# A language-model tower on one core: expert dots put between the small steps of the norms, the mixing product a turn earlier, row scalings dealt out anew

## The chip, the cores and the metric

One core of a Trainium2 chip. The metric is the device time of one execution in microseconds; less is better. The kernel is fp32 throughout.

## What is computed

Two layers on 16 sequences of 512 tokens with 128 features. Layer 0 takes embeddings of the tokens, runs four recurrent threads and four windowed attentions beside them, mixes the threads, and adds a feed-forward part that picks experts by product keys. Layer 1 is full attention, then attention over the 16 best keys. Only layer 0 is touched. Its core, cut:

```python
def step(h, xt):                                  # 4 threads k, 16 sequences b
    gh = einsum('kij,kbj->kbi', whh, h) + bhh[:, None, :]
    r = sigmoid(xr + hr); z = sigmoid(xz + hz); n = tanh(xn + r * hn)
    h = (1.0 - z) * n + z * h
attn = softmax(q k^T / sqrt(D) + window mask)     # 5 to 8 tokens back
beat = einsum('kij,kbtj->kbti', w_beat, concat([gru_out, attn_out]))
thr = layer_norm(beat + x[None], norm_g, norm_b)
out = layer_norm(einsum('ij,btj->bti', w_mix, merged) + x, bn_g, bn_b)
...
s, idx = top_k(sub_scores, 8)                     # per head, two key halves
best_s, best_pos = top_k(all_scores, 8)           # 8 heads x 8 = 64 experts a token
x = einsum('nd,nhkd->nhk', q_tok, w_down[indices])
vals = gelu(x) * softmax(best_s)
out = einsum('nhk,nhkd->nd', vals, w_up[indices])
```

## The kernel before

`layer0` is the first stage, `layer1` the second. The first stage goes through the tokens in 64 tiles of 8 time steps by 16 sequences, 128 rows. Each engine runs its own program of rounds, `round_` (one for PE, ACT, DVE, POOL and SP each), and the order of the calls in it, written out by hand, is the order of the work; engines meet at semaphores only. Round n does, for several tiles at once:

- `gru_step`, steps 0 to 7 of tile n: PE multiplies (`gru_step`, then `gate_inputs` for the step to come), ACT takes the tanh of the two gates (`gru_gates`, L684), DVE forms the candidate (L905 to L907), ACT its tanh (`gru_new`, L689), DVE the new h (L910, L911), PE turns it (`gru_turn`, L495), ACT copies it back (`gru_keep`, L694). This chain is recurrent from step to step and round to round.
- The attention window of tile n (`window_queries`, `window_scores`, `window_mask`, `window_exp`, `window_inv`, `window_probs`, `window_turn`, `window_rows`).
- For tile n - 1: `beat` (PE), `norm_threads` (DVE), `scale_thr` (ACT), `turn_thr` (PE, then ACT's four copies at L707), `mix` (PE, L523 and L525), `norm_mixture` (DVE, L936 on), `turn_q`, `key_queries`, `key_products`, and the first two `key_tops`.
- For tile n - 2: the other two `key_tops`, `best_pairs`, `expert_rows`, `expert_probs`, and the record (`mid`) that SP stores.
- For tile n + 1: embedding, `make_x` (DVE), `turn_x` (PE L467), `keep_rows` (ACT).
- Expert work, in rounds 4 to 67, for the tiles of the first half: `now` is a half tile (32 of its 64 experts a token) that the round works on, in two groups e = 0 and 1 of 16 rows; `before` is the half of the round before. POOL gathers the rows (`gather`), DVE takes the product with the down row (`down`, L1015, here called a dot: one instruction and a short read of its sum), then the polynomial of the GELU (`gelu_in_`), ACT the tanh (`gelu`), DVE the weight (`weigh`), ACT scales the up row by it (`scale_up`, L760, 16 a group), PE adds the 16 rows of a group into bank S[0] with 32 passes (`add_up`, L591), DVE adds the bank to the tile (`add_half`).

`norm_threads` and `norm_mixture` get 1/sqrt of the variance by a seed and three Newton steps (`rsqrt`, L99 to L129): a chain of instructions on 1 to 5 numbers a row, each needing the one before. The class `Steps` keeps this in order:

```python
def then(self, ins):
    ins.then_inc(self.sem, 1)
    self.n += 1
    self.eng.wait_ge(self.sem, self.n)
```

Before the change the dots are dealt over the recurrent steps by a table `DOTS`: of group 0 five each around steps 0 and 1 and six around step 2, of group 1 three each around steps 4 and 5 and ten around step 6, one of each set inside the step, between DVE's two halves of it. PE does group 0's sums of the round before after `window_queries`, group 1's after the turn of x and q, ahead of the turn of step 4. The rounds 8 to 59 are a loop of four rounds a pass.

## Time and profile before

| | |
|---|---|
| median of 3 runs | 8264.01 us (8253.27 to 8264.97) |
| the profiled execution | 8257.04 us |
| its span | 8254.9 us |
| PE busy | 6775.9 us (82%) |
| DVE busy | 6342.3 us (77%) |
| ACT busy | 3796.4 us (46%) |
| POOL busy | 4204.0 us (51%) |
| mean granted clock of TensorE | 0.855 |

The page splits the span in 40 slices; the first stage fills the first 19 or so. A timeline row gives start and length in us, engine, line of the code, operation, output and inputs, and in brackets how long the engine stood idle just before and for whom.
### The profile page before, as it was taken

To read this page: it belongs to the slowest core of one execution; us is meant where nothing else is said; L and a number is where in the kernel's file an instruction comes from. 1 tells how busy PE (TensorE), PEld (TensorE's weight loads), DVE (VectorE), ACT (ScalarE), POOL (GpSimd) and SP (SyncE) were. 2 spreads that over 40 slices of the span, in tenths; PEclk is the share of its full clock that TensorE was granted. 3 is DMA by queue.
4 is the path that set the end of the run, shared out by engine and by line. 5 is a ranking of instruction groups with operands and counts; after the bars stand their busy time and mean duration, and the time that the engine had idled before them with its cause. 6 is when DMAs were issued, how large, how long until landed. Compare 5 with 4: busy or idle time off the path is not lost.

```text
span 8254.9 us, 146597 instructions
## 1 busy us (share of the span) xinstructions
PE 6775.9 (82%) x43408; PEld 4572.8 (55%) x43408; DVE 6342.3 (77%) x27797; ACT 3796.4 (46%) x11186; POOL 4204.0 (51%) x4365
## 2 busy tenths in 40 slices
PE   7888787888878788886248888888888888998999
PEld 3444444444444444444226666666666666666676
DVE  5878787887878787886235888788888888888886
ACT  3444444444444444443224555455555554555452
POOL 1555555555555555556677655555555556555000
PEclk9989999998999899997568888888888888888895
DMA  1222222222222222223333322222222222222000
GB/s 48 82 77 81 79 81 78 80 79 74 80 79 81 78 80 79 75 82 93 105 105 103 90 69 69 70 74 79 74 67 68 71 72 81 72 67 66 4 3 2
DMA packets 255364, 597.82 MB, mean 72 GB/s; under 512 B 73512, under 2 KB 120748, under 8 KB 254384
## 3 DMA queue, kind: packets, MB, share of 16 engines
q0 software_dynamic: 198656, 541.33, 22.5%
q1 hardware_dynamic: 55856, 46.42, 1.8%
q8 instruction: 377, 6.18, 0.3%
q14 instruction: 475, 3.89, 0.1%
HBM read 568.59 MB, written 18.87 MB: 71 GB/s over the span
## 4 chain that ended last, share of the span: by engine, by line
PE 26%; DVE 11%; issue 7%; POOL 4%; ACT 4%; DVEq 0%; DMA 0%; SPq 0%; ACTq 0%; POOLq 0%
PE U L1585 4%; PE SA L1490 4%; PE FO L1558 4%; POOL rows L1418 4%; PE AO L1499 3%; PE FT L1513 2%; ACT rows L1682 2%; PE AT L1513 2%; DVE rows L1854 2%; PE R L1447 2%; DVE f_s L1801 2%; DVE top_b L1808 1%; DVE f_s L1809 1%; PE SF L1546 1%; DVE a_nmax L1790 1%
## 5 line engine op out<-in xcount | busy, mean ns | idle before, releaser
L434 POOL DMA_INDIRECT rows<-experts_dram,fm_of x2048 | 1971.7, 963 | 1102.6 <-issue 606.8
L1418 POOL DMA_INDIRECT rows<-experts_dram,fm x2048 | 1977.4, 966 | 1010.5 <-issue 590.0
L1641 ACT ACTIVATE a_p<-SA,a_nmax 128x512 f32<-128x512 f32 x512 | 352.2, 688 | 1181.7 <-DVE a_nmax L1790 1181.6
L1854 DVE CUSTOM_DVE_ANT_0 rows<-rows,fm 128x128 f32<-128x128 f32 x2048 | 595.4, 346 | 293.6 <-DMA rows<-experts_dram,fm 282.1
L1490 PE MATMUL SA<-k_t_seq,q_t_seq 64*128 64x512 f32 x1024 | 696.3, 766 | 150.0 <-ACT a_p L1641 139.4
L1796 DVE MAX8 top_a<-SF 128x8 f32<-128x512 f32 x512 | 357.5, 698 | 567.2 <-PE SF L1546 516.1
L1499 PEld LDWEIGHTS AO<-v_a_seq,a_pt 128*128 128x128 f32 x4096 | 600.0, 218 | 240.1 <-issue 137.2
L1546 PE MATMUL SF<-k_f_seq,q_f_seq 64*128 64x512 f32 x1024 | 724.8, 795 | 0.6 <-ACT f_e L1657 0.5
L760 ACT ACTIVATE rows<-rows,val 128x128 f32<-128x128 f32 x2048 | 694.6, 402 | 44.7 <-DVE val L1030 44.7
L1585 PE MATMUL U<-rows,ident 128*128 128x128 f32 x4096 | 523.6, 290 | 190.8 <-ACT rows L1682 190.8
L689 ACT ACTIVATE nn<-np 128x128 f32<-128x128 f32 x512 | 158.4, 309 | 1128.6 <-DVE np L906 1128.6
L591 PE MATMUL S<-rows,ident 128*128 128x128 f32 x4096 | 606.1, 319 | 61.6 <-DVE fm_of L1038 31.4
L1585 PEld LDWEIGHTS U<-rows,ident 128*128 128x128 f32 x4096 | 521.1, 208 | 238.1 <-issue 238.1
L1558 PEld LDWEIGHTS FO<-v_f_seq,f_pt 128*128 128x128 f32 x4096 | 616.0, 230 | 42.9 <-issue 39.7
L1558 PE MATMUL FO<-v_f_seq,f_pt 128*128 128x17 f32 x4096 | 634.3, 290 | 2.0 <-ACT f_pt L1663 2.0
L591 PEld LDWEIGHTS S<-rows,ident 128*128 128x128 f32 x4096 | 600.7, 237 | 63.6 <-DVE fm_of L1038 31.9
L1682 ACT ACTIVATE rows<-rows,val 128x128 f32<-128x128 f32 x2048 | 623.0, 393 | 19.0 <-DVE val L1874 18.9
L1499 PE MATMUL AO<-v_a_seq,a_pt 128*128 128x64 f32 x4096 | 602.9, 298 | 30.6 <-ACT a_pt L1647 30.5
L487 PE MATMUL G<-w_hh,h_t_of 128*16 128x384 f32 x4096 | 473.1, 537 | 154.3 <-ACT h_t_of L694 112.7
L1015 DVE CUSTOM_DVE_ANT_0 rows<-rows,fm_of 128x128 f32<-128x128 f32 x2048 | 518.1, 287 | 98.2 <-DMA rows<-experts_dram,fm_of 56.0
L475 PE MATMUL G<-gate_bias,bias_rows 128*32 128x512 f32 x4096 | 572.7, 633 | 0.4 <-ACT x_t L679 0.4
L1647 ACT COPY a_pt<-AT 128x512 f32<-128x512 f32 x512 | 297.1, 580 | 574.9 <-PE AT L1513 574.7
(243 smaller groups left out, 14302.6 us busy)
## 6 DMA issues: line engine op xcount, KB each, us to landing
rows<-experts_dram,fm_of POOLq DMA_INDIRECT x2048
rows<-experts_dram,fm POOLq DMA_INDIRECT x2048
mid<-rec_of SPq DMA_DIRECT2D x64, 192.0 KB, 2.1
fm_of<-mid SPq DMA_DIRECT2D x32, 192.0 KB
pe_rows<-pe_dram SPq DMA_DIRECT2D x64, 64.0 KB, 1.7
fm<-mid SPq DMA_DIRECT2D x32, 128.0 KB
out<-h_mid_seq SPq DMA_DIRECT2D x64, 64.0 KB
hidden<-fm_of SPq DMA_DIRECT2D x32, 64.0 KB
```

Source lines behind the costliest of these rows:

```text
L434: pool.indirect_dma_start(out=rows[:, j, :], out_offset=None, in_=d["experts"], in_offset=bass.IndirectOffsetOnAxis(ap=idx_of(fm[mp])[:, j ...
L475: pe.matmul(g[k * QUAD:(k + 1) * QUAD, :], bias_rows[:, k, :], gate_bias[:, :], start=True, stop=False, skip_group_check=True)
L591: x = pe.matmul(S[0][:, 0:P], ident[:, :], rows[:, g * GS + j, P:2 * P], start=(e == 0 and j == 0), stop=(e == 1 and j == GS - 1))
L760: nc.scalar.activation(row, row, ACT.Copy, scale=val[:, g * GS + j:g * GS + j + 1]).then_inc(up_scaled, 1)
L1418: pool.indirect_dma_start(out=rows[:, j, :], out_offset=None, in_=d["experts"], in_offset=bass.IndirectOffsetOnAxis(ap=fm[:, q, P + j:P + ...
L1490: pe.matmul(SA[:, :], q_t[par][half, h // 2, c * P:(c + 1) * P], k_t[par][half, h // 2, :], start=True, stop=True).then_inc(a_scores, 1)
L1499: m = pe.matmul(AO[:, h * DH:(h + 1) * DH], a_pt[:, u % 2, j, :], v_a[par][:, j, h * DH:(h + 1) * DH], start=(h == 0 and j == 0), stop=(j ...
L1546: pe.matmul(SF[:, :], q_f[par][half, c * P:(c + 1) * P], k_f[par][half, h % PARTS, :], start=True, stop=True).then_inc(f_scores, 1)
L1558: m = pe.matmul(FO[:, h * (HD + 1):(h + 1) * (HD + 1)], f_pt[:, u % 2, j, :], v_f[par][:, j, h, :], start=(n == 0 and j == 0), stop=(j == ...
L1585: m = pe.matmul(U[:, 0:P], ident[:, :], rows[:, g * GS + j, P:2 * P], start=(j == 0), stop=(j == GS - 1))
L1682: nc.scalar.activation(row, row, ACT.Copy, scale=val[:, j:j + 1]).then_inc(up_scaled, 1)
L1854: own.mark(V.tensor_tensor_reduce(row, row, fm[:, q, 0:P], 1.0, 0.0, ALU.mult, ALU.add, xd[:, j:j + 1]))
```

## The change

Every engine's instructions stay the same but for their order.

- `then` takes `between`, which may issue one dot; the wait that follows then lets that one instruction pass (`self.n - apart`). The chains of both norms get it: up to 12 dots of group 0 in `norm_threads`, all 16 of group 1 in `norm_mixture`. `DOTS` and the dots inside the recurrent steps go; what a chain has no room for stands ahead of it or behind it.
- DVE: `gelu_in_` and `weigh` of group 0 stand before step 3, those of group 1 around `best_pairs` in the same round (its weighing was in the next round), `add_half` before the mixture's norm.
- PE: `mix` ahead of the turn of step 3. Group 1's sums of the round before go after `window_scores`, ahead of the turn of step 2. Group 0's are done in the round itself, ahead of the turn of step 7.
- ACT: 16 scalings of group 0 from behind step 3's candidate to step 6; of group 1 eight at the end of the round and eight at the start of the next; `scale_thr` in two pieces; `turn_thr` and the GELU's tanh ahead of the gates of step 3.

```diff
+    def then(self, ins, between=None):
         ins.then_inc(self.sem, 1)
         self.n += 1
-        self.eng.wait_ge(self.sem, self.n)
+        apart = between() if between else 0
+        self.eng.wait_ge(self.sem, self.n - apart)
...
@@ PE round_
-                if before:
-                    add_up(*before, 0)
                 if gru:
                     gru_turn(n, 1)
                     gru_step(n, 2, par)
                     window_scores(n)
+                if before:
+                    add_up(*before, 1)
+                if gru:
                     gru_turn(n, 2)
                 if mixing:
                     turn_thr(n - 1)
                 if gru:
                     gru_step(n, 3, par)
-                    gru_turn(n, 3)
                 if mixing:
                     mix(n - 1, odd)
                 if gru:
+                    gru_turn(n, 3)
                     gru_step(n, 4, par)
                 if inputs:
                     turn_x(n + 1, (r + 1) % 4)
                 if mixing:
                     turn_q(n - 1, odd)
-                if before:
-                    add_up(*before, 1)
...
                 if inputs:
                     gate_inputs(n + 1, 0, odd)
+                if now:
+                    add_up(*now, 0)
                 if gru:
                     gru_turn(n, 7)
...
@@ ACT round_
                     gru_gates(n, 2)
-                second(5, 6)
+                if mixing:
+                    scale_thr(n - 1, range(0, 2))
                 if gru:
                     gru_new(n, 2)
                 if mixing:
-                    scale_thr(n - 1)
+                    scale_thr(n - 1, range(2, K))
                 if gru:
                     gru_keep(n, 2, par)
-                second(6, 8)
+                if mixing:
+                    turn_thr(n - 1)
+                if now:
+                    gelu(now[0], 2 * now[2])
                 if gru:
                     gru_gates(n, 3)
                     gru_new(n, 3)
-                if now:
-                    gelu(now[0], 2 * now[2])
-                if mixing:
-                    turn_thr(n - 1)
+                first(0, 2)
...
                 if gru:
                     gru_keep(n, 4, par)
+                if now:
+                    gelu(now[0], 2 * now[2] + 1)
+                if gru:
                     window_probs(n)
                 if inputs:
                     keep_rows(n + 1, odd)
-                first(0, 2)
+                first(3, 7)
                 if gru:
                     gru_gates(n, 5)
...
                 if mixing:
                     key_queries(n - 1)
+                first(10, 12)
                 if gru:
                     window_turn(n)
                     gru_gates(n, 6)
...
                     gru_keep(n, 6, par)
                     window_rows(n)
-                first(8, 11)
+                first(15, GS)
+                third(0, 3)
                 if gru:
                     gru_gates(n, 7)
...
@@ DVE norm_mixture
-                own.then(V.bn_stats(stats_m[:, :], mixture))
-                own.then(V.bn_aggr(mv_m[:, :], stats_m[:, :]))
-                rsqrt(nc, own, rstd_m[:, :], mv_m[:, 1:2], nt, 1, LN_EPS)
+                own.then(V.bn_stats(stats_m[:, :], mixture), between)
+                own.then(V.bn_aggr(mv_m[:, :], stats_m[:, :]), between)
+                rsqrt(nc, own, rstd_m[:, :], mv_m[:, 1:2], nt, 1, LN_EPS, between)
...
@@ DVE round_
+                if gru:
+                    gru_step(n, 0)
+                rest(0, 2)
                 if topk:
                     key_tops(n - 2, 2)
                     key_tops(n - 2, 3)
-                if before:
-                    weigh(before[0], 2 * before[2] + 1, before[1])
-                step(1)
+                if gru:
+                    gru_step(n, 1)
                 if mixing:
-                    norm_threads(n - 1, inputs)
+                    norm_threads(n - 1, inputs, lambda: dot(0))
...
+                rest(0)
+                if gru:
+                    gru_step(n, 2)
+                if now:
+                    gelu_in_(m, 2 * half)
...
                     window_mask(n, par)
-                step(3)
                 if now:
-                    gelu_in_(m, 2 * half)
+                    weigh(m, 2 * half, mp)
+                if gru:
+                    gru_step(n, 3)
+                if before:
+                    add_half(*before)
                 if mixing:
-                    norm_mixture(n - 1, odd)
+                    norm_mixture(n - 1, odd, lambda: dot(1))
+                rest(1)
                 if inputs:
                     make_x(n + 1, (r + 1) % 4)
-                if now:
-                    weigh(m, 2 * half, mp)
                 if gru:
                     window_inv(n)
-                step(4)
+                    gru_step(n, 4)
+                if now:
+                    gelu_in_(m, 2 * half + 1)
                 if topk:
                     best_pairs(n - 2)
-                step(5)
-                if before:
-                    add_half(*before)
+                if now:
+                    weigh(m, 2 * half + 1, mp)
```

The same in the instructions as each engine gets them, at three places (line numbers of the changed kernel are one or more higher). First PE around the mixing product, from the turn of step 3 to the sums of the second group; before:

```order
L495 MATMUL G<-ident,h_rows 128x128
L523 MATMUL S<-ident,x_t 128x128
L525 MATMUL S<-w_mix,thr_t 128x128 x4
L487 MATMUL G<-w_hh,h_t_of 16x384 x4
L475 MATMUL G<-gate_bias,bias_rows 32x512 x4
L478 MATMUL G<-w_ih,x_t 32x384 x4
L464 REGISTER_ALU
L467 MATMUL S<-ident,x_tok_of 128x128
L561 MATMUL S<-ident,rec_of 128x128
L590 REGISTER_ALU
L591 MATMUL S<-rows,ident 128x128 x4
```

and now, from the gate inputs of step 4:

```order
L479 MATMUL G<-w_ih,x_t 32x384 x4
L524 MATMUL S<-ident,x_t 128x128
L526 MATMUL S<-w_mix,thr_t 128x128 x4
L495 REGISTER_ALU
L496 MATMUL G<-ident,h_rows 128x128
L488 MATMUL G<-w_hh,h_t_of 16x384 x4
L476 MATMUL G<-gate_bias,bias_rows 32x512 x4
L479 MATMUL G<-w_ih,x_t 32x384 x4
L465 REGISTER_ALU
L468 MATMUL S<-ident,x_tok_of 128x128
L562 MATMUL S<-ident,rec_of 128x128
L495 REGISTER_ALU
```

The mixing product (`w_mix`) has moved ahead of the turn of h, and behind the turns of x (`x_tok_of`) and q (`rec_of`) the next turn of h follows at once, not the sums (`rows`).

Second PE at the end of a round, from the product of step 7 on; before:

```order
L487 MATMUL G<-w_hh,h_t_of 16x384 x4
L575 REGISTER_ALU
L579 MATMUL S<-keys,qh_t 128x256 x2
L475 MATMUL G<-gate_bias,bias_rows 32x512 x4
L478 MATMUL G<-w_ih,x_t 32x384 x4
L494 REGISTER_ALU
L495 MATMUL G<-ident,h_rows 128x128
```

and now:

```order
L488 MATMUL G<-w_hh,h_t_of 16x384 x4
L576 REGISTER_ALU
L580 MATMUL S<-keys,qh_t 128x256 x2
L476 MATMUL G<-gate_bias,bias_rows 32x512 x4
L479 MATMUL G<-w_ih,x_t 32x384 x4
L588 ISA
L591 ISA
L592 MATMUL S<-rows,ident 128x128 x4
```

Sums of the first group, four quads of which the first is shown, now stand ahead of the turn of step 7 (`G<-ident,h_rows`).

Third DVE at the start of the mixture's norm; before:

```order
L936 BN_STATS stats_m<-S 128x6
L937 BN_AGGR mv_m<-stats_m 128x2
L104 TENSOR_SCALAR nt<-mv_m 128x1
L105 TENSOR_SCALAR nt<-nt 128x1
L106 TENSOR_SCALAR rstd_m<-nt 128x1
L108 TENSOR_SCALAR nt<-nt 128x1
```

and now, from `add_half` on:

```order
L1051 TENSOR_TENSOR fm_of<-fm_of,S 128x128
L949 BN_STATS stats_m<-S 128x6
L1028 ISA rows,xd<-rows,fm_of 128x128
L1028 ISA xd 128x1
L950 BN_AGGR mv_m<-stats_m 128x2
L1028 ISA rows,xd<-rows,fm_of 128x128
L1028 ISA xd 128x1
L105 TENSOR_SCALAR nt<-mv_m 128x1
L1028 ISA rows,xd<-rows,fm_of 128x128
L1028 ISA xd 128x1
L106 TENSOR_SCALAR nt<-nt 128x1
L1028 ISA rows,xd<-rows,fm_of 128x128
```

Behind each small operation stands a dot (`ISA rows,xd`) with the read of its sum (`ISA xd`).

## Rows read from the trace of the kernel before

**Rows 1.** busy time by stretch, step 0 of round 5 to 63
```profile
275.50:3753.80 3478.30, 2817.14 (x20765) 1679.42 (x20765) 2802.35 (x14965) 1576.79 (x5452) 1854.19 (x1973) 0.91 0.27 79
```

**Rows 2.** waits, 400 to 3700 us; who, for whom: total us, times, longest
```profile
PE S L467 <- DVE x_tok_of L881: 277.5, 55, 5.9
DVE stats_m L936 <- PE S L525: 217.6, 55, 4.2
...
DVE rows L1015 <- remote: 38.3, 12, 3.3
```

**Rows 3.** timeline of DVE: steps 0, 3 to 7 and the next 0
```profile
2013.34 0.28 DVE L905 SCALAR_TENSOR_TENSOR np<-rz,G 128x128 f32<-128x128 f32 x1
...
2031.39 0.28 DVE L905 SCALAR_TENSOR_TENSOR np<-rz,G 128x128 f32<-128x128 f32 x1
...
2037.71 0.30 DVE L936 BATCH_NORM_STATS2 stats_m<-S 128x6 f32<-128x128 f32 x1 [4.23 <-PE S L525]
...
2046.56 0.28 DVE L905 SCALAR_TENSOR_TENSOR np<-rz,G 128x128 f32<-128x128 f32 x1
...
2055.98 0.29 DVE L905 SCALAR_TENSOR_TENSOR np<-rz,G 128x128 f32<-128x128 f32 x1 [3.71 <-ACT rz L684]
...
2062.95 0.28 DVE L905 SCALAR_TENSOR_TENSOR np<-rz,G 128x128 f32<-128x128 f32 x1
...
2066.97 0.29 DVE L905 SCALAR_TENSOR_TENSOR np<-rz,G 128x128 f32<-128x128 f32 x1 [0.73 <-ACT rz L684]
...
2073.81 0.28 DVE L905 SCALAR_TENSOR_TENSOR np<-rz,G 128x128 f32<-128x128 f32 x1
```

**Rows 4.** timeline of PE, the same round: both sums, step 2, window's scores
```profile
2019.47 3.74 PE L591 MATMUL S<-rows,ident 128*128 128x128 f32 x32
...
2023.62 0.84 PE L487 MATMUL G<-w_hh,h_t_of 128*16 128x384 f32 x8 [0.30 <-ACT h_t_of L694]
...
2025.89 1.99 PE L541 MATMUL S<-x_t,q_t 128*128 128x256 f32 x8
...
2046.51 6.42 PE L591 MATMUL S<-rows,ident 128*128 128x128 f32 x32
```

**Rows 5.** timeline of DVE, end of the threads' norm and two dots behind it
```profile
2025.88 0.17 DVE L121 SCALAR_TENSOR_TENSOR rstd<-nt,rstd 128x5 f32<-128x5 f32 x1
2026.09 0.16 DVE L930 SCALAR_TENSOR_TENSOR shift<-mv,rstd 128x4 f32<-128x4 f32 x1
2026.16 0.28 DVE L1015 CUSTOM_DVE_ANT_0 rows<-rows,fm_of 128x128 f32<-128x128 f32 x1
...
2026.37 0.29 DVE L1015 CUSTOM_DVE_ANT_0 rows<-rows,fm_of 128x128 f32<-128x128 f32 x1
```

**Rows 6.** timeline of ACT, same round: threads' copies, step 5's h, step 6's gates
```profile
2033.64 1.49 ACT L707 ACTIVATE thr_t<-S,norm_b,norm_g 128x128 f32<-128x128 f32 x4
...
2058.69 0.21 ACT L694 COPY h_t_of<-G 128x64 f32<-128x64 f32 x1 [1.03 <-PE G L495]
...
2061.75 0.48 ACT L684 ACTIVATE rz<-G 128x256 f32<-128x256 f32 x1
```

**Rows 7.** timeline of PE, round 3, without expert work
```profile
185.57 1.06 PE L525 MATMUL S<-w_mix,thr_t 128*128 128x128 f32 x8
...
194.81 0.48 PE L467 MATMUL S<-ident,x_tok_of 128*128 128x128 f32 x1 [5.91 <-DVE x_tok_of L881]
...
197.16 1.48 PE L487 MATMUL G<-w_hh,h_t_of 128*16 128x384 f32 x8 [0.30 <-ACT h_t_of L694]
...
204.57 0.27 PE L495 MATMUL G<-ident,h_rows 128*128 128x128 f32 x1
```

**Rows 8.** busy time by stretch, behind the gap of round 3
```profile
200.00:202.00 2.00, 2.00 (x14) 0.64 (x7) 1.72 (x8) 0.46 (x2) 1.70 (x2) 0.50 0.11 33
```

**Rows 9.** timeline of POOL: last gather of a round; first of the end
```profile
2076.99 0.95 POOL L434 DMA_INDIRECT rows<-experts_dram,fm_of  x1 [0.30 <-issue]
...
3821.21 0.95 POOL L434 DMA_INDIRECT rows<-experts_dram,fm_of  x1 [9.30 <-PE S L591]
```

133 lines of the change are left out of this document (66 added, 67 removed).

## The prediction

> **What bounds the kernel now.** I read the busy time by stage first, then the longest waits of the first stage, then one of its rounds engine by engine. The first stage runs 64 tiles as rounds; from step 0 of round 5 to step 0 of round 63, 58 rounds take 3478.3 us, 59.97 us each, and in them PE and DVE are each busy 81%, ACT 45%, POOL 53% [rows 1]. No engine is full, so the order of the waits decides. Three waits come back nearly every round: PE for the next tile's x from DVE, DVE for the mixing product from PE, and DVE 3.3 us in 12 rounds at the loop's branch [rows 2]. The branch alone puts 3.1 us on 12 rounds; without it a round is 59.3 us.
>
> DVE's own clock of a round is the start of the eight recurrent steps [rows 3]: 0, (6.7, 13.3), 18.05, 33.22, 42.64, 49.61, 53.63 and 60.47 us, where the next begins. (This round is 1.1 us above the mean of the undisturbed ones, since TensorE's clock came back late in it.) The reader is to see two holes: 4.23 us before the mixture's statistics, and 3.71 us before step 5. The second has its cause on PE: as soon as x and q are turned, PE does 32 product passes of row sums, which took 6.42 us, against 3.74 us for the same 32 earlier in the round [rows 4]: after its idle time TensorE works mostly at the lower of its two clocks, 1.2 GHz of 2.4. Only then does it turn step 4's h.
>
> **The change part by part.** Offsets are from step 0; a "dot" is one expert row's product on DVE.
>
> *Dots in the gaps.* In a dependent chain of small operations the next starts 0.21 us after the last; a dot that waits for nothing starts 0.07 us after a small operation and holds DVE 0.21 us [rows 5]. So a dot put into a gap costs 0.07 + 0.21 - 0.21, some 0.08 us, where a dot by itself costs 0.21. That is my value; its bounds are 0, and 0.21 if it hides nothing. 12 go into the threads' norm, 16 into the mixture's, 4 stay by themselves. Against this, six dots stood inside the recurrent steps, in the wait for the second tanh, at no cost; that cover is lost. 26 x 0.21 = 5.5 us of dots becomes 28 x 0.08 + 4 x 0.21 = 3.1 us: 2.4 us of DVE's work, not the 5 us that 28 hidden dots suggest.
> The Trainium skill, VectorE: DVE Perf Modes, section "The DRAIN you can't avoid", says the opposite of such a saving: the next operation does not start until the pipe is empty, leaving semaphores out changes nothing, and only fewer operations help. By it a gap would hide nothing, and the sum would be that of rival 1. In rows 5 the dot starts 0.09 us before the 0.16 us operation ahead of it ends, so I go by the row.
>
> *Step 0 to step 3: 18.05 becomes 19.8.* DVE loses 13 paid dots (2.73) and the old second weighing (0.29), gains 12 gaps (0.96), 4 dots (0.85) and the first half's GELU polynomial (0.57): 17.4. At the round's start PE now comes from its sums and still owes a key product and the beat's products before it turns step 0, so step 1 waits some 0.7 us: 18.1. PE turns step 1 at 8.6, starts step 2 at 9.2 and then needs 2.3 for it with its gate inputs (start to start), 1.9 for the window's scores and 3.6 for the moved sums [rows 4], so it turns step 2 at 17.0 and the threads by 17.8; ACT takes 1.5 for four copies [rows 6] and only then the tanh, which is there at 19.5. DVE's weighing ahead of step 3 waits 1.3 for it and takes 0.3. So this part gets longer by 1.75.
>
> *Step 3 to step 4: 15.17 becomes 11.4.* The mixing product now stands ahead of the turn of step 3, and PE comes to it from unbroken work. In round 3, which has no expert work, its eight passes took 1.06 us at the full clock [rows 7]. It is ready at 21.2, DVE's step 3 and add_half end at 21.5: the 4.23 goes whole. Also gone are the polynomial (0.57), the weighing (0.29) and a dot (0.21); added are add_half (0.2) and 16 gaps (1.28): 15.17 - 4.23 - 1.07 + 1.48 = 11.35.
>
> *Step 4 to step 5: 9.42 becomes 6.1.* The sums no longer stand ahead of the turn: minus 3.71, minus two dots (0.42), plus second polynomial and weighing (0.86): 6.15. ACT's path (turn of h 33.5, normalising the window 1.6, four scalings 1.2, gates) ends at 37.0, DVE is free at 37.2; they are level.
>
> *Step 5 to step 6: 6.97 becomes 8.0.* PE idles from 24.5 until x at 31.15, 6.7 us, so its clock falls as before, and now the small work stands behind the gap, not the sums. Round 3 shows just this: x turned at 194.81, step 5's block at the granted clock 0.50, the turn of step 5 at 204.57, 9.76 us later [rows 7, 8]. That gives 40.9; copy of h 0.3; then ACT takes 3.06 until the gates [rows 6], plus 0.6 for two scalings now put in between, plus 0.4 to DVE: step 6 at 45.3, where DVE is free at 42.9. DVE loses 2.4 us here, about what the gaps gave it.
>
> *Step 6 to 7, and to the next step 0.* 4.02 becomes 4.6 (PE's window rows end late, one more scaling), and 6.84 becomes 7.0: the sums of the first half, 3.6 us, now stand between step 7's product and its turn, and DVE covers all but 1.4 us of that with the key maxima.
>
> *POOL and SP.* A round's second gather was issued until 2076.99, 3.2 us into the round that uses it [rows 9]; its first dot is wanted at 21.5 instead of 33. It hangs on ACT's copy of the embedding, which comes earlier; 15 us stay. The first gather's buffer comes free at 54.9 instead of 70; POOL has other gathers until 58. SP's stores and the load of the next records stand where they stood, and their tile is added to earlier. All at nothing, covered by POOL's idle time (47%). At the end that cover is gone: from 3821.21 POOL gathers six groups without a break [rows 9], starting 67.4 us after step 0 of round 63; that becomes some 55: minus 12.
>
> **The sum.** 19.8 + 11.4 + 6.1 + 8.0 + 4.6 + 7.0 = 56.9 us a round against 59.3: 2.4 us, in 60 rounds 144. At the loop's branch PE is now on the path with its own refetch, some 0.7 us worse, 12 times: plus 8. The end: minus 12. The second stage is untouched. The profiled execution took 8257.0 (span 8254.9); minus 148 gives 8109. The median of the runs shown is 7 above it: **8116 us**.
>
> **Rivals.**
> 1. *The gaps hide nothing.* Each costs 0.13 us more. The 12 in the threads' norm stay behind PE's 17.0; the 16 in the mixture's are on the path: 2.1 us, a round of 59.0, 8264 - 18 + 8 - 12 = 8242 us. Against it speak rows 5; for it, that no row shows a dot between two operations that depend on each other, with a wait that passes over it. The rule of the Trainium skill above is this case.
> 2. *Slower: TensorE's clock stays low longer.* Before, 32 dense passes followed the gap and brought the clock back. Now a lone turn, a wait and step 5's block follow. If the clock only returns behind step 6's block, key queries, window turn and step 6's block at half rate put 5.3 us on the path (3.0 + 2.3): 62.2 a round, 8264 + 60 x 2.9 - 4, about 8434 us. It decides from 2.4 us a round. Against it: in round 3 the clock was back 7 us after x, at the end of step 5's block. For it: three such rounds are few. The Trainium skill, TensorE: Matmul & The Clock Gate, Part 1, says that the slow state is the default and that activity releases it, which leaves this open.
> 3. *No change that can be measured.* Rival 1 together with a clock that on average returns 0.4 us later than in round 3: 59.4 a round, 8264 + 6 - 4 = 8266 us, within 0.2% of now (some 16 us, about what a measurement can tell from no change).
>
> **Chances and range.** The forecast 0.73, rival 1 alone 0.12, rival 3 0.07, rival 2 0.06, anything else slower 0.02. Faster by over 0.2% is the first two, 0.85; within 0.2%, 0.07; slower, 0.08. The forecast's own range: without the wait ahead of step 3 a round is 1.2 us shorter, about 8040; with a clock 0.7 us later and the level paths of steps 4 and 5 missing each other by 0.5 us, 8190. To reach 8 in 10 with some margin the range takes in rival 1: 8040 to 8245.
>
> **What would show it.** Right: a round of some 57 us; no wait of DVE for the mixing product; PE's wait for x still 6 to 7 us and the granted clock 0.5 behind it; a wait of 2 to 3 us before step 6; a small operation and the dot behind it at a pitch near 0.29 us; last expert dot of the first stage some 150 us earlier. Wrong: a pitch of 0.41 (rival 1); granted clock 0.5 beyond step 6 (rival 2); a DMA wait at the first dot of the mixture's norm, which I price at nothing; or DVE waiting for ACT in more steps than 3 and 6, which would mean that the new order of the scalings is worse than I read it.

## The result, and the profile after it

| | before | after |
|---|---|---|
| median of 3 runs | 8264.01 us | 8017.69 us (8004.87 to 8021.81) |
| span of the profiled execution | 8254.9 us | 8003.1 us |
| PE, DVE busy | 82%, 77% | 83%, 77% |
| mean granted clock | 0.855 | 0.858 |

The ratio is 0.9702, with a 95% interval of 0.9680 to 0.9724: faster by 3.0%. I had forecast 8116 us and a range from 8040 to 8245; the kernel is 22 us below that range. The span fell by 251.8 us where I had 148.

The busy time by stretch of the kernel after, in four stretches (first the 58 rounds from step 0 of round 5 to step 0 of round 63, then what stands ahead of them, then from there to the last expert dot of the first stage, and the second stage):

```profile
265.59:3528.45 3262.86, 2687.59 (x20768) 1546.38 (x20764) 2651.15 (x14965) 1595.26 (x5453) 1848.70 (x1973) 0.92 0.29 84
0.00:265.59 265.59, 195.64 (x1482) 95.61 (x1486) 175.22 (x830) 93.97 (x312) 72.22 (x87) 0.93 0.20 62
3528.45:3709.00 180.55, 88.70 (x622) 68.65 (x614) 114.69 (x741) 65.38 (x224) 121.85 (x128) 0.73 0.34 99
3709.00:8003.00 4294.00, 3645.95 (x20544) 2710.05 (x20544) 3244.18 (x11264) 2059.57 (x5199) 2157.36 (x2179) 0.81 0.23 67
```

The 58 rounds took 3262.9 us, 56.26 each, where they took 3478.3 [rows 1]: 215.4 us of the 251.8. DVE has the same 14965 instructions and is busy for 151 us less, PE for 130 us less. In the 46 of these rounds that hold no branch of the loop DVE's busy time fell from 48.3 to 45.7 us a round and its idle time from 11.0 to 10.1. Before round 5 there are 9.9 us less (275.5 became 265.6). From step 0 of round 63 to the last dot of the first stage it is 181.0 us instead of 196.4, 15.4 less. The second stage, from that dot on, took 4294 us instead of 4305; nothing in it was changed, and it took 4282 to 4320 us in the kernels below, so these 11 us belong to no step.

The waits of the kernel after, 400 to 3500 us (total us, times, longest):

```profile
PE S L468 <- DVE x_tok_of L897: 361.0, 55, 6.6
DVE np L920 <- ACT rz L686: 346.5, 209, 3.7
...
DVE g L1042 <- ACT g L753: 46.3, 55, 1.0
DVE np L920 <- remote: 7.3, 2, 3.7
...
PE G L488 <- issue: 21.4, 14, 2.1
```

The wait of DVE for the mixing product (217.6 us in all [rows 2]) is gone. PE's wait for x has grown from 277.5 to 361.0 us over the same 55 rounds: PE is done with step 4's block earlier against DVE's norm, and nothing of its work fills the longer gap. DVE's wait at the loop's branch (38.3 us, 12 times [rows 2]) has shrunk to 7.3 us, twice. DVE waits for ACT's gates 209 times, some four times a round: in the 46 rounds without a branch 2.04 us on average ahead of step 0, 0.33 ahead of step 1, 1.93 ahead of step 6 and 2.19 ahead of step 7, and never ahead of steps 2 to 5. Before it waited ahead of step 5 (2.92) and step 7 (0.64), and hardly anywhere else.

DVE's timeline of round 30, the starts of the steps and what stands ahead of steps 1, 3 and 4:

```profile
1671.82 0.29 DVE L920 SCALAR_TENSOR_TENSOR np<-rz,G 128x128 f32<-128x128 f32 x1 [1.54 <-ACT rz L686]
...
1678.27 0.29 DVE L920 SCALAR_TENSOR_TENSOR np<-rz,G 128x128 f32<-128x128 f32 x1 [0.41 <-ACT rz L686]
...
1690.85 0.18 DVE L1042 SCALAR_TENSOR_TENSOR g<-g,xd 128x16 f32<-128x16 f32 x1 [0.89 <-ACT g L753]
...
1691.16 0.29 DVE L920 SCALAR_TENSOR_TENSOR np<-rz,G 128x128 f32<-128x128 f32 x1
...
1692.68 0.28 DVE L1051 TENSOR_TENSOR fm_of<-fm_of,S 128x128 f32<-128x128 f32 x1
1692.88 0.29 DVE L949 BATCH_NORM_STATS2 stats_m<-S 128x6 f32<-128x128 f32 x1
...
1702.31 0.26 DVE L920 SCALAR_TENSOR_TENSOR np<-rz,G 128x128 f32<-128x128 f32 x1
```

The mixture's statistics (L949) follow the addition of the halves with no bracket: nothing is waited for, against 4.23 us in [rows 3]. PE's timeline of the same round, the mixing product and what stands around x:

```profile
1691.70 1.06 PE L526 MATMUL S<-w_mix,thr_t 128*128 128x128 f32 x8
...
1702.36 0.48 PE L468 MATMUL S<-ident,x_tok_of 128*128 128x128 f32 x1 [6.57 <-DVE x_tok_of L897]
...
1704.71 1.48 PE L488 MATMUL G<-w_hh,h_t_of 128*16 128x384 f32 x8 [0.30 <-ACT h_t_of L696]
...
1712.45 0.27 PE L496 MATMUL G<-ident,h_rows 128*128 128x128 f32 x1
```

and the busy time by stretch behind the gap (the granted clock is the number behind the five busy times):

```profile
1704.00:1706.00 2.00, 1.70 (x13) 0.49 (x17) 1.93 (x11) 1.56 (x6) 0.00 (x0) 0.50 0.04 8
...
1708.00:1710.00 2.00, 2.00 (x12) 0.90 (x5) 1.65 (x8) 1.26 (x5) 1.70 (x2) 0.50 0.13 37
1710.00:1712.00 2.00, 2.00 (x18) 2.00 (x18) 1.97 (x5) 0.06 (x1) 1.44 (x2) 0.91 0.22 66
```

So the clock is at 1.2 GHz behind the gap until about 1710, back at 2.4 GHz when the turn of step 5 comes, and that turn comes 10.1 us after x (1702.36 to 1712.45), as round 3 had shown (9.76 [rows 7]).

To compare kernels I took the starts of DVE's eight steps in every round from the timeline and averaged the 46 rounds between round 5 and round 62 that hold no branch of the loop (the 12 that do stand in the last column but one). All in us; the ratios are to runs of the kernel before on the same chip:

| kernel | 0 to 3 | 3 to 4 | 4 to 5 | 5 to 6 | 6 to 7 | 7 to next 0 | round | with branch | ratio |
|---|---|---|---|---|---|---|---|---|---|
| before | 18.10 | 14.86 | 8.63 | 7.11 | 3.93 | 6.70 | 59.33 | 62.42 | 1 |
| predicted | 19.8 | 11.4 | 6.1 | 8.0 | 4.6 | 7.0 | 56.9 | | 0.982 |
| after | 19.23 | 11.14 | 6.07 | 7.83 | 4.42 | 7.13 | 55.83 | 57.90 | 0.9702 |
| x_wait_dot | 19.90 | 13.18 | 6.07 | 7.71 | 4.42 | 7.14 | 58.42 | 59.99 | 0.9883 |
| x_only_gaps | 18.15 | 15.76 | 8.82 | 6.27 | 4.71 | 6.26 | 59.96 | 62.81 | 1.0047 |
| x_gaps_mix | 18.17 | 15.77 | 8.82 | 6.27 | 4.71 | 6.25 | 59.99 | 62.80 | 1.003 |
| x_mix_late | 19.19 | 12.57 | 6.07 | 8.07 | 4.42 | 7.13 | 57.45 | 60.09 | 0.9822 |
| x_copies_late | 18.50 | 13.25 | 6.07 | 8.17 | 4.42 | 7.13 | 57.55 | 59.83 | 0.9842 |
| x_sums_back | 18.52 | 11.18 | 9.62 | 6.20 | 4.42 | 5.55 | 55.49 | 58.14 | 0.9686 |
| x_first_back | 21.73 | 11.19 | 6.07 | 7.77 | 4.42 | 5.55 | 56.74 | 59.72 | 0.9783 |
| x_warm | 19.34 | 11.15 | 6.08 | 7.45 | 4.42 | 7.13 | 55.58 | 57.78 | 0.9705 |
| x_warm2 | 19.55 | 11.15 | 6.07 | 6.17 | 4.42 | 7.13 | 54.51 | 56.58 | 0.9598 |
| x_fill | 18.63 | 11.29 | 6.27 | 7.28 | 4.42 | 7.13 | 55.02 | 56.42 | 0.9635 |
| x_fill_late | 18.65 | 11.25 | 6.27 | 6.71 | 4.42 | 7.71 | 55.01 | 56.49 | 0.9636 |
| x_fill_late_warm | 18.77 | 11.80 | 6.28 | 5.76 | 4.25 | 7.71 | 54.57 | 56.93 | 0.9599 |
| x_fill_first | 18.27 | 11.18 | 6.27 | 7.56 | 4.42 | 5.56 | 53.25 | 55.74 | 0.9534 |
| x_fill_first_warm | 18.82 | 11.18 | 6.27 | 6.17 | 4.42 | 5.55 | 52.40 | 56.61 | 0.9494 |

### The profile page after: what moved, and what is told of

Read it like the earlier page. It is cut to its first block, busy times and chain, and to the rows that moved or that the text cites. A ratio compares the mean times of both kernels' runs of the same rounds, so it can differ in the third digit from the quotient of the medians.

```text
span 8003.1 us, 146606 instructions
## 1 busy us (share of the span) xinstructions
PE 6617.9 (83%) x43408; PEld 4420.7 (55%) x43408; DVE 6185.2 (77%) x27797; ACT 3814.2 (48%) x11186; POOL 4200.1 (52%) x4365
## 4 chain that ended last, share of the span: by engine, by line
PE 26%; DVE 12%; issue 7%; POOL 4%; ACT 4%; DVEq 0%; DMA 0%; SPq 0%; ACTq 0%; POOLq 0%
PE U L1604 4%; PE SA L1509 4%; PE FO L1577 4%; POOL rows L1437 4%; PE AO L1518 4%; PE FT L1532 2%; ACT rows L1701 2%; PE AT L1532 2%; DVE rows L1873 2%; DVE f_s L1820 2%; PE R L1466 2%; DVE top_b L1827 1%; DVE f_s L1828 1%; PE SF L1565 1%; DVE a_nmax L1809 1%
## 5 line engine op out<-in xcount | busy, mean ns | idle before, releaser
L762 ACT ACTIVATE rows<-rows,val 128x128 f32<-128x128 f32 x2048 | 710.8, 398 | 1.8 <-DVE val L1043 1.8
L1701 ACT ACTIVATE rows<-rows,val 128x128 f32<-128x128 f32 x2048 | 623.1, 393 | 19.0 <-DVE val L1893 18.8
L1028 DVE CUSTOM_DVE_ANT_0 rows<-rows,fm_of 128x128 f32<-128x128 f32 x2048 | 560.1, 282 | 49.1 <-DMA rows<-experts_dram,fm_of 49.1
L476 PE MATMUL G<-gate_bias,bias_rows 128*32 128x512 f32 x4096 | 589.8, 650 | 0.4 <-ACT x_t L681 0.4
L592 PE MATMUL S<-rows,ident 128*128 128x128 f32 x4096 | 490.9, 279 | 68.0 <-ACT rows L762 68.0
L592 PEld LDWEIGHTS S<-rows,ident 128*128 128x128 f32 x4096 | 478.7, 194 | 108.7 <-issue 72.3
L696 ACT COPY h_t_of<-G 128x64 f32<-128x64 f32 x512 | 108.6, 212 | 871.6 <-PE G L496 871.6
## 6 DMA issues: line engine op xcount, KB each, us to landing
mid<-rec_of SPq DMA_DIRECT2D x64, 192.0 KB, 2.1
fm_of<-mid SPq DMA_DIRECT2D x32, 192.0 KB, 2.4
```

Source lines behind the costliest of these rows:

```text
L476: pe.matmul(g[k * QUAD:(k + 1) * QUAD, :], bias_rows[:, k, :], gate_bias[:, :], start=True, stop=False, skip_group_check=True)
L592: x = pe.matmul(S[0][:, 0:P], ident[:, :], rows[:, g * GS + j, P:2 * P], start=(e == 0 and j == 0), stop=(e == 1 and j == GS - 1))
L762: nc.scalar.activation(row, row, ACT.Copy, scale=val[:, g * GS + j:g * GS + j + 1]).then_inc(up_scaled, 1)
L1701: nc.scalar.activation(row, row, ACT.Copy, scale=val[:, j:j + 1]).then_inc(up_scaled, 1)
```

## The experiments

### What a dot in a gap costs: x_wait_dot

DVE's timeline of the kernel after, at the start of the threads' norm (L105, L106: small operations that need each other; L1028: a dot):

```profile
1681.38 0.17 DVE L105 TENSOR_SCALAR nt<-mv 128x5 f32<-128x5 f32 x1
1681.46 0.28 DVE L1028 CUSTOM_DVE_ANT_0 rows<-rows,fm_of 128x128 f32<-128x128 f32 x1
...
1681.67 0.16 DVE L106 TENSOR_SCALAR nt<-nt 128x5 int32<-128x5 int32 x1
```

A dot starts 0.08 us after the small operation, and the next small operation 0.21 us after the dot: 0.29 us for both, where a small operation alone takes 0.21 [rows 5]. The experiment makes each gap wait for the dot as well:

```diff
-        apart = between() if between else 0
-        self.eng.wait_ge(self.sem, self.n - apart)
+        if between:
+            between()
+        self.eng.wait_ge(self.sem, self.n)
```

> The changed kernel, but the operation behind a gap waits for the dot in it too. Theory (a dot in a gap is nearly free because the wait lets it pass): pitch of a small operation and its dot 0.29 us becomes about 0.41; the 16 in the mixture's norm are on the path (plus 1.9 us a round), the 12 in the threads' norm hide behind PE's turn of step 2, so a round of 57.8 us and about 8018 + 60 x 1.9 = 8132 us. Rival (the gaps are worth nothing, the gain is all from the other moves): within 16 us of 8018.

Measured: 8160.19 us, ratio 0.9883 (0.9866 to 0.9899). Its timeline at the same place:

```profile
1745.96 0.23 DVE L106 TENSOR_SCALAR nt<-mv 128x5 f32<-128x5 f32 x1
1746.04 0.28 DVE L1029 CUSTOM_DVE_ANT_0 rows<-rows,fm_of 128x128 f32<-128x128 f32 x1
...
1746.37 0.17 DVE L107 TENSOR_SCALAR nt<-nt 128x5 int32<-128x5 int32 x1
```

The pitch is 0.41 instead of 0.29: waiting for a dot's result costs 0.12 us more than waiting for the small operation in front of it. In the mixture's norm 16 of these gave 2.04 us (3 to 4), the theory's term. The 12 in the threads' norm lengthened step 1 to 2 by 1.44 and gave 0.67 in all up to step 3; I had them covered by PE. So the gaps hide most of a dot, as forecast. The Trainium skill, VectorE: DVE Perf Modes, says in "The DRAIN you can't avoid" that an operation does not start until the pipe of the one before it is empty and that leaving a semaphore out changes nothing; the prediction took only this from it. The same section goes on that a next operation that is not held starts earlier. The rows agree with that: the dot starts 0.09 us before the end of the operation ahead of it.

### Do the parts add up: x_only_gaps and x_gaps_mix

The first puts the dots of the changed kernel into the kernel before and leaves all else (PE's and ACT's orders, the polynomials, the sums) as it was. The second also swaps PE's mixing product and the turn of step 3:

```diff
                     gru_step(n, 3, par)
-                    gru_turn(n, 3)
                 if mixing:
                     mix(n - 1, odd)
                 if gru:
+                    gru_turn(n, 3)
```

> The kernel before with the dots' places of the changed kernel alone (dots in the two norms, rests behind them); TensorE's and ACT's orders, the place of the sums and of the polynomials stay as before. Theory 'they only work together': the wait for the mixing product (4 us, ended by ACT's late copies of the threads) and the wait ahead of step 5 (3.7 us) stay, so shorter work of DVE before step 3 gains some 0.9 us (18.1 to 17.2), step 3 to 4 loses 1.1 (14.9 to 16), the rest stays: the round goes from 59.3 to about 59.1 and the kernel takes about 8240 us. Rival 'the parts add up': the gaps alone give what taking them away cost in the changed kernel, 154 us: about 8098.

> The same, and the mixing product ahead of the turn of step 3; the sums, the polynomials and ACT's scalings and copies still as before. Theory: in the kernel before TensorE's mixing product waits for ACT's copies of the threads (they stand behind the tanh of the first GELU, behind step 3), not for the turn, so the order on TensorE alone gives nothing: about 8240 us, as without it. Rival 'the parts add up': another 107 us less (what putting it back cost in the changed kernel), about 7990 if the gaps count too, 8135 if they don't.

Measured: 8292.61 us, ratio 1.0047 (1.0030 to 1.0064), and 8282.99 us, ratio 1.0030 (1.0018 to 1.0043). Both are slower than before, by more than the theory had said (it expected a gain of 0.2 us a round and got a loss of 0.6), and the swap of the mixing product alone moved no segment by more than 0.02 us. PE's timeline of x_gaps_mix tells why, and ACT's of the same moment:

```profile
2048.88 0.83 PE L479 MATMUL G<-w_ih,x_t 128*32 128x384 f32 x8
2052.69 0.49 PE L524 MATMUL S<-ident,x_t 128*128 128x128 f32 x2 [2.98 <-ACT thr_t L708]
2053.01 1.65 PE L526 MATMUL S<-w_mix,thr_t 128*128 128x128 f32 x8
```

```profile
2051.03 0.22 ACT L752 ACTIVATE g<-g 128x16 f32<-128x16 f32 x1 [1.39 <-DVE g L1021]
2051.15 1.49 ACT L708 ACTIVATE thr_t<-S,norm_b,norm_g 128x128 f32<-128x128 f32 x4
```

PE now comes to the mixing product early and waits 2.98 us for ACT's copies of the threads. ACT makes them behind the tanh of the GELU, which waits for DVE's polynomial, which stands behind step 3. This is a chain over three engines, and PE's order is only its last link. And with DVE's wait still there, the shorter dots are repaid as longer waits: between 400 and 3500 us DVE waits for ACT's gates 182 times, 337.8 us in all, instead of 107 times and 187.8 us. In the 46 rounds of x_only_gaps DVE is busy for 46.1 us a round, where it was 48.3 before, and idle for 13.8 instead of 11.0.

### The two other links: x_mix_late and x_copies_late

x_mix_late is the changed kernel with the swap of PE undone. x_copies_late is the changed kernel with ACT's copies late:

```diff
-                if mixing:
-                    turn_thr(n - 1)
                 if now:
                     gelu(now[0], 2 * now[2])
                 if gru:
                     gru_gates(n, 3)
                     gru_new(n, 3)
+                if mixing:
+                    turn_thr(n - 1)
```

> The changed kernel, but the mixing product stands behind the turn of step 3 again. Theory (the product has no slack in the changed round, DVE is there 0.1 us after it): the turn waits for DVE's step 3 at 21.1 us, product and its copy end 22.7, DVE waits 1.7 us for it: a round 57.5 us, about 8118 us. Rival (the product has slack, the 4.23 us hole went because of the other moves): under 0.3 us a round, 8018 to 8036.

> The changed kernel, but ACT makes its four copies of the turned threads behind the second tanh of step 3, as before, not ahead of the GELU's tanh. Theory: the copies end at 1692.8 instead of 1690.7 us in the round that I read, the mixing product 1 us behind them, DVE starts the mixture's norm about 1.0 us later against the round, 60 rounds: about 8066 us, and DVE waits for the mixing product again by some 1.5 us. Rival (the order on TensorE is what counts, the copies are covered): about 8006.

Measured: 8113.41 us, ratio 0.9822 (0.9804 to 0.9840), and 8130.78 us, ratio 0.9842 (0.9826 to 0.9859). The first is the theory's number, though not quite its way: DVE waits 1.3 us for the mixing product (72.0 us, 54 times), not 1.7, and step 5 to 6 is 0.24 longer. The second has the theory's sign at nearly twice its size: 1.7 us a round, where I had 1.0. The wait for the mixing product is back in it:

```profile
DVE stats_m L949 <- PE S L526: 108.7, 54, 2.0
```

2.0 us a round instead of 1.5, and step 5 to 6 is 0.34 longer. So taking one link out of the changed kernel costs 1.6 to 2.6 us a round (a wait for each dot 2.6, PE's order 1.6, the copies 1.7), and putting two into the kernel before, the dots' new places and PE's order, costs 0.6 to 0.7. (The two sides are not quite the same step: x_wait_dot leaves the dots in the gaps.) ACT's copies and DVE's polynomial had no run of their own in the kernel before.

### Where the row sums stand: x_sums_back and x_first_back

x_sums_back is the changed kernel with both halves of PE's sums, and the addition of the halves, in their old places; x_first_back has only the first half back:

```diff
                     window_queries(n, par)
+                if before:
+                    add_up(*before, 0)
...
-                if now:
-                    add_up(*now, 0)
                 if gru:
                     gru_turn(n, 7)
```

> The changed kernel with TensorE's 32 row sums back in their two old places (first half behind the window's queries, second ahead of the turn of step 4) and the addition of the halves behind DVE's step 5 again; all else as changed. Theory: the wait ahead of step 5 comes back whole (step 4 to 5 from 6.1 to 8.6 us), step 5 to 6 falls to about 7.0 since the dense sums bring the clock back, step 7 to the next 0 falls by 0.4, the wait ahead of step 3 goes (0.9): the round from 55.8 to about 56.6, the kernel about 8055 us; the dots then end again some 196 us behind step 0 of round 63 (181 now), 15 us more: about 8070. Rival 'the sums cost the same wherever they stand': about 8006.

> The changed kernel with only the first half's 16 sums back behind the window's queries; the second half stays ahead of the turn of step 2. With both halves back the kernel had not become slower (0.9686 of before): step 7 to the next 0 fell from 7.13 to 5.55 us and step 4 to 5 rose by the same. Theory 'TensorE has room for one half in each of the two places, and the first half's new place ahead of step 7's turn costs 1.6 us': with both halves ahead of the turn of step 2 that turn comes some 3 us later, step 3 by 2.0, against 1.6 gained at step 7: about 8030 us. Rival 'there is room for both': about 7910.

Measured: 7998.02 us, ratio 0.9686 (0.9665 to 0.9708), and 8081.65 us, ratio 0.9783 (0.9767 to 0.9799). For the first, theory (8055 to 8070 us) and result part, and the rival (8006) is right: the kernel is no slower than with the sums moved (the intervals of 0.9686 and 0.9702 overlap). Step 4 to 5 became 3.55 us longer, not 2.5. PE's timeline of round 30 of x_sums_back:

```profile
1691.48 0.47 PE L468 MATMUL S<-ident,x_tok_of 128*128 128x128 f32 x1 [6.55 <-DVE x_tok_of L897]
...
1691.97 5.27 PE L592 MATMUL S<-rows,ident 128*128 128x128 f32 x32
1697.07 0.27 PE L496 MATMUL G<-ident,h_rows 128*128 128x128 f32 x1
...
1702.68 0.30 PE L496 MATMUL G<-ident,h_rows 128*128 128x128 f32 x1
```

The sums hold the turn of step 4 for 5.3 us, but the turn of step 5 comes 11.2 us after x (1691.48 to 1702.68), only 1.1 later than in the changed kernel, since the clock is back when they end: the granted clock from 1696 to 1698, 4.5 to 6.5 us behind x, is 1.00, where in the changed kernel it is still 0.50 from 1708 to 1710, 5.6 to 7.6 us behind x. Step 5 to 6 is 1.63 us shorter, and step 7 to the next 0, with no sums ahead of step 7's turn, 1.58 shorter. Together: 3.55 - 1.63 - 1.58 - 0.71 (0 to 3) = -0.4 us a round. The last dots of the first stage come 192.9 us behind step 0 of round 63 instead of 181.0, so the 12 us that I had forecast for the end do belong to the moved first half (x_first_back: 192.0).

x_first_back came out 0.9783 where the theory had 8030 us and the rival 7910. The move of the first half costs 1.58 us at step 7, and both halves do not fit ahead of the turn of step 2: step 2 to 3 went from 5.73 to 8.42 us, 2.7 where I had 2.0. DVE's wait for the tanh of the GELU says so:

```profile
DVE g L1042 <- ACT g L753: 173.2, 54, 3.2
```

### What the clock costs: x_warm and x_warm2

The changed kernel with products of PE that nobody reads, in the gap: x_warm has 22 of them ahead of x's turn, x_warm2 has

```diff
+                if inputs and mixing and gru:
+                    for _ in range(27):
+                        pe.matmul(S[1][:, 0:P], ident[:, :], ident[:, :], start=True, stop=True, skip_group_check=True)
                 if inputs:
                     turn_x(n + 1, (r + 1) % 4)
```

and the same with 4 behind q's turn and 1 behind step 4's.

> The changed kernel with 22 products added on PE in its idle time before the turn of x, written to a part of a bank that nobody reads. Theory (PE's clock falls in that idle time and the slow work behind it makes DVE wait 2 us before step 6): granted clock 1.00 through step 5, the stretch from step 5 to step 6 falls from 7.8 to about 5.8 us, a round 53.9, about 7898 us in spite of more work. Rival (ACT's work ahead of the gates of step 6 ends last whatever the clock): 7.5 us or more from step 5 to 6, about 8018.

> The changed kernel with idle products of TensorE in all three holes behind the mixing work: 27 ahead of x's turn, 4 behind q's turn, 1 behind step 4's turn (22 ahead of x alone left idle times of 1.46, 1.14 and 0.30 us, and the clock still fell). Theory 'the clock behind the gap costs 1.6 to 2 us a round': the granted clock stays 1.0 in most rounds, step 5 to 6 goes from 7.8 to about 6.1 us, the round from 55.8 to 54.2, the kernel about 7905 us. Rival 'step 6 is held by ACT's work, not by the clock': step 5 to 6 stays at 7.3 to 7.8 although the clock is 1.0, the kernel about 8000.

Measured: 8011.82 us, ratio 0.9705 (0.9689 to 0.9721), and 7934.43 us, ratio 0.9598 (0.9579 to 0.9617). The theories had 7898 and 7905. The first missed: the clock fell all the same, in 51 of the 58 rounds, only later. Busy time by stretch of x_warm behind x's turn at 1692.8:

```profile
1692.00:1694.00 2.00, 0.44 (x2) 0.20 (x2) 1.61 (x9) 0.65 (x3) 0.00 (x0) 1.00 0.04 11
1694.00:1696.00 2.00, 1.36 (x9) 0.52 (x13) 1.90 (x10) 1.15 (x5) 0.00 (x0) 0.52 0.08 22
1696.00:1698.00 2.00, 2.00 (x12) 0.39 (x8) 1.97 (x20) 2.00 (x7) 0.18 (x1) 0.50 0.00 0
```

PE had been idle for 1.46 us ahead of x and for 1.14 us ahead of the next turn, and had done two lone turns between. With more products in these holes, in x_warm2, where PE is idle for 0.39 us ahead of x and 0.24 ahead of the next turn, behind x's turn at 1660.6:

```profile
1662.00:1664.00 2.00, 1.77 (x19) 0.88 (x23) 1.90 (x11) 1.48 (x6) 0.00 (x0) 1.00 0.03 9
1664.00:1666.00 2.00, 2.00 (x24) 1.07 (x13) 1.97 (x20) 2.00 (x9) 0.36 (x2) 1.00 0.00 0
```

and over its 58 rounds, where the kernel after has 0.92:

```profile
258.59:3444.89 3186.30, 2994.84 (x24480) 1936.14 (x24476) 2652.60 (x14964) 1597.53 (x5453) 1841.29 (x1974) 1.00 0.30 87
```

Step 5 to 6 went from 7.83 to 6.17 us, as the theory had it (6.1), and the round to 54.51. The low clock behind the gap costs 1.7 us at that step and 1.3 us a round (0.32 us is lost again at 0 to 3). The Trainium skill, TensorE: Matmul & The Clock Gate, Part 1, says that the slow state is the default and activity releases it; these rows agree.

### Using the gap: x_fill, x_fill_late, x_fill_first, and with idle products

x_fill puts the second half's sums behind step 4's block, ahead of x's turn (and the addition of the halves behind DVE's step 4). x_fill_late also moves all 16 scalings of the second half into the next round. x_fill_first is x_fill with the first half's sums back behind the window's queries. The two named _warm add 13, 4 and 1 idle products.

```diff
-                if before:
-                    add_up(*before, 1)
                 if gru:
                     gru_turn(n, 2)
...
                     gru_turn(n, 3)
                     gru_step(n, 4, par)
+                if before:
+                    add_up(*before, 1)
                 if inputs:
```

> The changed kernel with the second group's sums in PE's idle time ahead of the turn of x, and the tile's addition behind step 4. Theory (PE's path to the turn of step 2 makes the tanh 0.9 us late, and the idle time lowers the clock): the wait before step 3 goes (minus 0.9), and from step 5 to 6 minus 2.0: a round 52.9, about 7845 us. Rival (only one of both is on the path): 7898 or 7965.

> The changed kernel with the second half's sums in the gap ahead of x (which took it to 0.9635 of before, 55.02 us a round) and with all 16 scalings of the second half in the next round, where ACT waits for TensorE; nothing of ACT's stands between step 6's inputs any more. Theory 'ACT's scalings hold steps 6 and 7': step 6 to 7 goes from 4.4 to 3.7 us, step 5 to 6 from 7.3 to 6.7, the round to 53.7, the kernel about 7880 us. Rival 'ACT waits there for other work anyway, and is now late in steps 0 to 3': about 7955 or more.

> The same, with idle products of TensorE in what is left of the gap (13 ahead of x's turn, 4 behind q's, 1 behind step 4's), as in the run with 27, 4 and 1, which kept the granted clock at 1.0. Theory: the clock costs the filled kernel 1.1 us a round (step 5 to 6 at 7.3 against 6.2 with the clock up), beside what the scalings cost: step 5 to 6 at 5.7, the round at 52.7, the kernel about 7820 us. Rival 'one hides the other': as without the idle products, about 7880.

> The changed kernel with the second half's sums in the gap ahead of x (alone: 0.9635 of before, 55.02 us a round) and the first half's back behind the window's queries. Theory 'ahead of step 7's turn they cost 1.6 us, behind the queries nothing': step 7 to the next 0 from 7.1 to 5.55, the round 53.5, about 7860 us. Rival 'what step 7 gains, steps 1 and 2 lose to TensorE': about 7955.

> The same, with 13, 4 and 1 idle products of TensorE in the holes around x's turn. Theory: with the first half behind the queries TensorE no longer idles ahead of the turn of step 2 (where the clock fell in the last such run), so the granted clock stays 1.0; step 5 to 6 from 7.3 to 6.2: the round 52.4, about 7795 us. Rival 'the clock falls elsewhere': 7860 or more.

Measured: x_fill 7953.55 us (0.9635; 0.9619 to 0.9651), x_fill_late 7961.30 (0.9636; 0.9614 to 0.9658), x_fill_late_warm 7929.22 (0.9599; 0.9577 to 0.9621), x_fill_first 7874.28 (0.9534; 0.9518 to 0.9550), x_fill_first_warm 7844.21 (0.9494; 0.9478 to 0.9510). The theories had 7845, 7880, 7820, 7860 and 7795; only that of x_fill_first came within 20 us.

- x_fill: the wait ahead of step 3 is gone (2 to 3 fell by 0.86 us), but the clock still fell behind x in all 58 rounds: over the stretch from 3 us behind step 4 to 3 us behind step 5 it is 0.76 on average, where the changed kernel has 0.70 and x_warm2 1.00. Of the 2 us that the theory had at step 5 to 6, 0.55 came.
- x_fill_late: the theory fell. Step 5 to 6 gained the 0.57 us, step 6 to 7 nothing, and step 7 to the next 0 lost 0.58. Taking ACT's scalings away there moves the wait, not the end: DVE's wait ahead of step 6 fell from 1.43 to 0.86 us, that ahead of step 0 grew from 2.01 to 2.60.
- x_fill_late_warm: step 5 to 6 is 5.76 us as forecast (5.7), with the clock up behind x in all rounds. But 0.55 us is lost at step 3 to 4: with the sums gone from there, PE is idle for 2.04 us ahead of the turn of step 2 in the round below, and between steps 2 and 3 the granted clock fell in 39 of the 58 rounds. DVE waits 37 times for the mixing product, 43.5 us in all. The round is 54.57, where the theory, which built on a round of 53.7 for x_fill_late, had 52.7.

```profile
1650.66 0.33 PE L496 MATMUL G<-ident,h_rows 128*128 128x128 f32 x1 [2.04 <-DVE h_rows L932]
...
1651.35 1.42 PE L488 MATMUL G<-w_hh,h_t_of 128*16 128x384 f32 x8
```

- x_fill_first: the theory's 1.6 us at step 7 came, and nothing was lost at steps 1 and 2: the round is 53.25 us. This is the best kernel without idle products, 1.7% below the changed one by the ratios (0.9534 / 0.9702), though the clock behind x still falls (0.73 on average over the same stretch).
- x_fill_first_warm: step 5 to 6 is 6.17 as forecast and the undisturbed round 52.40, but the rounds with the loop's branch became longer, 56.61 instead of 55.74. PE's wait for its own instructions, 400 to 3500 us, was 41.7 us in x_fill_first and here

```profile
PE G L488 <- issue: 81.1, 12, 7.2
```

so of the 0.85 us gained in each of the 46 undisturbed rounds (39 us) the 12 others give 0.87 each back (10 us).

## Why the prediction was wrong

The direction stood and the mechanisms did in the main; the size did not. Of the 251.8 us of span, by the prediction's own terms (its 60 rounds are one ahead of round 5, the 58, and round 63):

| | forecast | measured |
|---|---|---|
| up to step 0 of round 5 | 2.4 | 9.9 |
| 58 rounds (46 undisturbed, 12 with the branch) | 131.2 | 215.4 |
| round 63 and the end | 14.4 | 15.4 |
| second stage | 0 | 11.1 |
| sum | 148 | 251.8 |

- **The failed term is the round: 2.4 us saved, 3.5 measured.** In 58 rounds the 1.1 us are 64 us, 51 of them in the 46 undisturbed ones. It is no single error: 0 to 3 came out 0.57 below my 19.8, 3 to 4 0.3 below, 5 to 6 and 6 to 7 0.2 below each, 7 to 0 0.1 above. The larger part is in waits that I had too long: ahead of step 1 it is 0.33 us on average, not 0.7, ahead of step 3's weighing 0.84 (46.3 us, 55 times), not 1.3, and ahead of step 6 1.93, not 2.4. One went the other way, ahead of step 0: 2.04, not 1.4. Together they give 0.66 of the 1.07 us. The rest is in what DVE does between these waits, up to half a microsecond a stretch and either way.
- **The round alone would not have left the range.** 8116 - 64 is 8052, and the range went down to 8040, which allowed for a round 1.2 us shorter. With the branch (20 us, next point) it is 8032; the first rounds (7.5) and the 11 us of the second stage, where nothing was changed, went the same way. The range let one term be off, not several together.
- **The loop's branch had the wrong sign: plus 8 forecast, minus 12 measured.** A round with the branch cost 3.1 us more than one without, now 2.1 (57.90 - 55.83). I had argued that PE is on the path with its own refetch. PE's waits at its own instructions were 41.6 us (12, at most 3.8) before and are 21.4 us in all now, at most 2.1 each; with the first half's sums not ahead of step 7's turn they are 41.7 us, at most 3.8 (x_fill_first), and DVE waits at the branch 12 times, 3.4 and 3.1 us on average, in x_first_back and x_fill_first, but only twice in the kernel after. Taking these sums away from step 7 makes a branch cost 3.0 us instead of 2.1 (x_first_back against after), and 2.5 instead of 1.4 (x_fill_first against x_fill). So the place of the sums accounts for most of the change; that both engines fetch while PE works through them is my reading. How much each engine's fetch accounts for stays open. The Trainium skill, Runtime: NRT & Kernel Launch, section "Instruction fetch mechanics", says that a taken branch whose target is not in the engine's current two pages of instructions forces a fetch of it before execution goes on; the waits at "issue" and "remote" above fit that.
- **The first rounds were priced at nothing and gave 6.9 us up to round 4.** Rounds 1 to 3 have no expert work, but they have ACT's copies and the mixing product; step 3 to 4 fell by about 2 us in each (rounds 1 to 3: 11.92 to 9.86; with the copies late it is 11.90 again). I had counted rounds with dots only.
- **Dots in the gaps: right.** 0.08 us, as x_wait_dot and the rows show; and the 12 in the threads' norm are not wholly covered by PE.
- **Step 3 to 4: right number (11.14 for 11.4), incomplete reason.** I put the 4.23 us down to PE's order. x_gaps_mix shows that this order gives nothing by itself, and x_copies_late that ACT's copies had to move too; that the polynomial had to, I read from x_gaps_mix's timeline. The sum had ACT's new order in it, so the number held.
- **Step 4 to 5: right number (6.07 for 6.1), but not a gain of the kernel.** The move of the sums takes 3.55 us away there and gives it all back at steps 6, 7 and 3: with the sums in their old places the kernel is as fast. I had priced the give-back at step 5 to 6 at 1.0 and step 7 at 0.2 against a kernel whose other parts also changed, which hid it; one sum for the move of the sums alone would have shown it.
- **The signs.** Most came as named. Of those for being wrong one came: DVE waits for ACT in more steps than 3 and 6, also ahead of 0, 1 and 7 (2.04, 0.33 and 2.19 us). The sign was badly put, since the sum itself had waits of 0.7 and 1.4 us ahead of steps 1 and 0. The last dots of the first stage come 241 us earlier, not some 150.
- **Rivals.** Gaps that hide nothing: ruled out by x_wait_dot. A clock low beyond step 6: it was 0.91 from 1710 to 1712, at the end of step 5's block. No change: out.

What stays open: what holds step 7 in x_only_gaps, where step 6 to 7 grew by 0.8 us though its dots had gone (step 5 to 7 takes 11.0 us in both kernels, so step 6 came earlier and step 7 did not), why step 0 to 1 is 0.3 us longer in x_warm2, and what ACT's new order of the scalings is worth, which only x_fill_late touches.

## What to carry to other kernels

A wait that ends at one engine can be held by a chain over three; find the last releaser of each link before moving one, since the dots' new places alone, and with PE's order, gave a small loss here (1.0047 and 1.003) and the whole change 3%. Price a moved block by itself, at the place that it leaves and at the place that it comes to: the row sums gave 3.6 us at one step and took it back at three others. Where an engine has a gap that is bounded by something else, put work there that stands on a path elsewhere: the second half's sums in the gap were worth 0.7%, and with the first half's away from step 7's turn 1.7%. And where a sum has many terms, let the range hold more than one of them being off the same way.

## What the hardware showed that I had not expected

- The clock fell behind short holes too: with 1.46, 1.14 and 0.30 us left open around two lone turns it fell to 1.2 GHz in 51 of 58 rounds (x_warm), and behind the hole ahead of step 2's turn (2.04 us in the round shown, 2.2 at most) in 39 of 58 (x_fill_late_warm). With the first three down to 0.39, 0.24 and none it was 1.00 on average over the rounds, and the kernel 1.1% faster.
- The cost of a loop's branch changes with what is queued in front of it: 3.1 us a pass before, 2.1 after, 3.0 with the first half's sums taken away from there (59.72 - 56.74), 4.2 with x_fill_first_warm (56.61 - 52.40).
- Waiting for a dot's result costs 0.12 us more than waiting for the small operation in front of it, though both run on the same engine: the next small operation starts 0.05 us behind the dot's end instead of 0.07 us ahead of it (1746.32 to 1746.37; 1681.74 and 1681.67).
